# Per-chunk loads of Q, K and a second K copy in an attention loop, with GpSimd copying the queries inside SBUF

### What is the reference?

```python
s_b = einsum('bhtd,bhnd->bhtn', q, k_c) / scale         # k_c: compressed blocks
out_c = softmax(where(c_ok, s_b, NEG)) @ v_c            # "C"
_, top_idx = top_k(where(c_ok, s_b, NEG), 4)            # 4 blocks per query
out_s = softmax(causal q.k over the 4 chosen blocks) @ v_s    # "S"
wmask = (abs(i - j) <= 32) & (i >= j)
out_l = softmax(where(wmask, q @ k.T / scale, NEG)) @ v       # "L"
out = (g0 * out_c + g1 * out_s + g2 * out_l) @ Wo
# beside it: top-2 of 8 experts, capacity 2048 rows, two matmuls with relu
x = x + out + ffn
```

### What was edited?

The queries in QX no longer come from DRAM: GpSimd copies the chunk's 96 x 512 queries from Q, 2 to 6 times over, with one tensor_copy per step (queries_of). The head's loads are 13 pieces (four each of Q, K and W, and C, the compressed part of K), each issued when its own region of the buffer is no longer read (step_after) and counted on a semaphore of its group (piece_group); TensorE waits for a group at the step that first reads it, instead of for the whole head. The order strings of all five engines and their starting points are new; SyncE's now start at step -2 for the mask rows (g) where they started at step 2, so its window begins half a window earlier against the other engines. The semaphores "landed", one set per phase before, are shared by all phases.

```diff
@@ -183,8 +184,35 @@
 
-PIECES_H = 12
-LOAD_COPIES = 2
+EVEN_HEAD = [("Q", 0), ("Q", 1), ("Q", 2), ("Q", 3), ("W", 0), ("W", 1), ("C", 0), ("K", 0), ("K", 1), ("K", 2), ("K", 3), ("W", 2),
+             ("W", 3)]
+ODD_HEAD = [("Q", 3), ("K", 3), ("W", 3), ("Q", 2), ("K", 2), ("W", 2), ("Q", 1), ("K", 1), ("W", 1), ("Q", 0), ("K", 0), ("C", 0),
+            ("W", 0)]
+
+
+def rises(s):
+
+    return s % BODY < NC
+
+
+def step_after(s, t, k):
+
+
+    last = {"Q": k, "C": NC - 1, "K": NC - 1, "W": min(k + 1, NC - 1)}[t] if rises(s) else {"C": NC - 1}.get(t, NC - 1 - k)
+    return s - 2 * NC + last + 1
+
+
+def piece_group(rising, t, k):
+
+
+    if rising:
+        return "W%d" % k if t == "W" else "R%d" % k
+    if t == "W":
+        return "W%d" % min(k + 1, NC - 1)
+    return "R%d" % (k if t == "Q" else NC - 1)
+
+
+GROUP_SIZES = {up: collections.Counter(piece_group(up, t, k) for t, k in order) for up, order in ((True, EVEN_HEAD), (False, ODD_HEAD))}
 
@@ -201,25 +229,25 @@
             "SP g": [("augdma", s, k) for k in copies], "SP t": [("store", s)],
-            "SP q": [("qload", s, k) for k in range(0, copies_of(c), LOAD_COPIES)],
-            "SP h": [("hload", s, n) for n in range(PIECES_H)] if s % NC == 0 else []}[eng + " " + letter]
+            "POOL q": [("qload", s)],
+            "SP h": [("hload", s, t, k) for t, k in (EVEN_HEAD if rises(s) else ODD_HEAD)] if s % NC == 0 else []}[eng + " " + letter]
 
...
 ORDER = {
-    "PE": ("ruuuvrruruurrrguururrvurrurruurrvkruruurrururuvrrugururvrurkuuruvrurururruuruvrrruuurrvurugruukuvrru"
-            "urururvrrvrurrururukururruuruvrgruuurvurrguuurvkkruururuguvrrruurururruvurrurvkruururruugvurrurruruu"
-            "rgvrurukrurururruvrr",
-            {"r": (3, 5), "u": (0, 0), "v": (-1, 0), "g": (2, 0), "k": (4, 0)}),
-    "ACT": ("eeeseeegeeeeseeekeeeeeesgeeeeekeeeeeeeeseeeeegkeeeeeeeseeeekeeeeegeeeegeeekkeeeegeseeeeeeekeeeeegees"
-            "eeegeekeeees",
-            {"e": (0, 0), "s": (-1, 0), "g": (2, 0), "k": (4, 0)}),
-    "DVE": ("rrrrrrrmrrrrrrrrrfrrrrrrrrcrrrrmrrrrrrrfrrrcrrrrmcrrrrrmrrfrrrrrrrrrcfrrmrrrrfrccrrmrrrrrrrfmrrrrrcr"
-            "rfrrrrrrmrrrrrrrcrrf",
-            {"r": (3, 5), "m": (3, 0), "f": (3, 0), "c": (4, 0)}),
-    "POOL": ("xxmafcmafcmchamfhacfmafccmafmafcmacfx",
-            {"x": (0, 0), "m": (3, 0), "a": (3, 0), "f": (3, 0), "c": (4, 0), "h": (4, 0)}),
-    "SP": ("hhhhhhthhhhhhgggtgtqqqggggtqqqggqqtqqgggggghhhhhhhhhhhhggggqggggqttggqgqtgqgqg",
-            {"h": (4, 0), "t": (-2, 0), "g": (2, 0), "q": (3, 0)}),
+    "PE": ("uuugvrurururruurrrvrurururuurrkvrurruuurvrrururugruurvrurruurvruurrururururukvrruururrvrurguururvrku"
+            "ururruvrrururuurrurvurruruugkrvururruukuvruuurgvurrruurukugurrvrrruuurrrvuruukruvrgruururruurvrrruuu"
+            "rgurvrurkuurruruvurr",
+            {"u": (0, 0), "g": (2, 0), "v": (-1, 0), "r": (3, 5), "k": (4, 0)}),
+    "ACT": ("seeegeeseeeeesekeeeeeeseegeeeeeeeeeeeeekseeeegeeekeeeeeeeeeesegkeeeeeeekeegeeeekgeeeseeeekeeegeeeees"
+            "egeeeekeeeee",
+            {"s": (-2, 0), "e": (0, 0), "g": (2, 0), "k": (4, 0)}),
+    "DVE": ("mrrrrrrrrrrrrrrcrrfrrrrrrrmrrrrrrrrrrrrfrrrrrcrrmrrrcrrrfrrrrmrrrrrrrfcrrmrcrrfmrrrrcrrfrrrrrrrmrcrr"
+            "rrfrrrrrmrrrrrrfrcrr",
+            {"m": (3, 0), "r": (3, 5), "c": (4, 0), "f": (3, 0)}),
+    "POOL": ("qmafcqqhqmacxfmqaqfcxmacfqmacfmacfmahcxfmcaqf",
+            {"q": (1, 0), "m": (2, 0), "a": (2, 0), "f": (2, 0), "c": (3, 0), "h": (4, 0), "x": (0, 0)}),
+    "SP": ("hggghgtghttgghghhhhhhhghtgtgggggggttghghhhggggghhhhhhggggghthhgh",
+            {"h": (4, 1), "g": (-2, 1), "t": (-5, 0)}),
 }
@@ -888,8 +916,8 @@
         filled = sem("b_filled")
-        kq_in = [sem(f"b_kq_in{i}") for i in range(2)]
-        qx_in = [sem(f"b_qx_in{i}") for i in range(4)]
+        piece_in = [{g: sem(f"b_in{i}_{g}") for g in GROUP_SIZES[i == 0]} for i in range(2)]
+        qx_ok = [sem(f"b_qx_ok{i}") for i in range(4)]
         aug_in = [[sem(f"b_aug_in{i}_{n}") for n in range(3)] for i in range(4)]
@@ -923,7 +951,6 @@
         consts_total = 16 * (len(consts) + 4)
-        LOADS = PIECES_H * 16
         HEADS_W = 2
@@ -939,9 +966,11 @@
 
-        def loads_through(w, r):
-            f = lambda c: len(range(0, copies_of(c), LOAD_COPIES))
-            return w * (16 * (f(SEQ[r % 4]) + f(SEQ[r % 4 + 4]))) + 16 * through_fourth(r, f)
+        def copied_through(w, r):
+            return w * (BODY // 4) + r // 4 + 1
+
+        def pieces_through(w, r, g):
+            return (w + r // BODY + 1) * (16 * GROUP_SIZES[rises(r)][g])
 
@@ -969,32 +998,22 @@
 
-        landed = {e: sem(f"b_landed_{e}") for e in "PDTS"}
+        landed = d["landed"]
         blk = ctx.enter_context(nc.Block())
...
         def _(sp):
-            def head_load(w, r, n):
+            def head_load(w, r, t, k):
 
                 p, head = r // NC % 2, w * HEADS_W + r // NC
-                t, k = divmod(n, PIECES_H // 3)
-                dst, src = (Q[p], K[p], KW[p])[t], d["qp_d" if t == 0 else "kp_d"][bass.ds(head, 1), :, :].rearrange("o r t -> r o t")
-                lo, hi = k * CH, TK if t == 1 and k == NC - 1 else (k + 1) * CH
-                if n == 0:
-                    wait(sp, s_full, units_before(w, r - NC))
-                    land(sp, landed["S"])
-                sp.dma_start(dst[0:QK, lo:hi].unsqueeze(1), src[:, :, lo:hi]).then_inc(kq_in[p], 16)
-
-            def step_load(w, r, k):
-
-                c, m, head = chunk_of(r), r % 4, w * HEADS_W + r // NC
-                n = min(LOAD_COPIES, copies_of(c) - k)
-                q = d["qp_d"][bass.ds(head, 1), :, c * CH:(c + 1) * CH].rearrange("o r t -> r o t").to_broadcast([QK, n, CH])
-                if k == 0:
-                    wait(sp, s_full, units_before(w, r - 3))
-                    land(sp, landed["S"])
-                sp.dma_start(QX[m][0:QK, k * CH:(k + n) * CH].rearrange("p (k t) -> p k t", k=n), q).then_inc(qx_in[m], 16)
+                dst = {"Q": Q, "K": K, "C": K, "W": KW}[t][p]
+                src = d["qp_d" if t == "Q" else "kp_d"][bass.ds(head, 1), :, :].rearrange("o r t -> r o t")
+                lo, hi = (T, TK) if t == "C" else (k * CH, (k + 1) * CH)
+                n = step_after(r, t, k)
+                wait(sp, s_full, units_before(w, n - 1) + 1 if t == "Q" else units_before(w, n))
+                land(sp, landed["S"])
+                sp.dma_start(dst[0:QK, lo:hi].unsqueeze(1), src[:, :, lo:hi]).then_inc(piece_in[p][piece_group(rises(r), t, k)], 16)
 
@@ -1022,9 +1041,7 @@
                     if it[0] == "hload":
-                        head_load(w, it[1], it[2])
-                    elif it[0] == "qload":
-                        step_load(w, it[1], it[2])
+                        head_load(w, *it[1:])
                     elif it[0] == "augdma":
@@ -1055,8 +1072,8 @@
                 q0 = c * CH
-                if s % NC == 0 and (kind == "scs" or kind == "loc" and r == 0):
-                    pe.wait_ge(kq_in[p], (w + s // BODY + 1) * LOADS)
+                if kind == "scs" or kind == "loc" and r == 0:
+                    pe.wait_ge(piece_in[p]["R%d" % c], pieces_through(w, s, "R%d" % c))
                 if kind == "scs":
@@ -1093,14 +1110,16 @@
 
-                c, p, m, v = chunk_of(s), s // NC % 2, s % 4, before(s, units_of) + u
+                c, p, m, v = chunk_of(s), s // NC % 2, s % 4, (before(s, units_of) + u) % UNITS_B
                 unit = units_before(w, s) + u
...
                 if u == 0:
-                    pe.wait_ge(qx_in[m], loads_through(w, s))
+                    pe.wait_ge(qx_ok[m], copied_through(w, s))
                 if u in first_units(c):
...
                     pe.wait_ge(aug_in[m][n], augs_through(w, s, n))
+                if u == 1 and "W%d" % c in piece_in[p]:
+                    pe.wait_ge(piece_in[p]["W%d" % c], pieces_through(w, s, "W%d" % c))
                 out, segs = S[slot_of(v)], banks_of(c)[u]
@@ -1180,7 +1199,7 @@
 
-                c, v = chunk_of(s), before(s, units_of) + u
+                c, v = chunk_of(s), (before(s, units_of) + u) % UNITS_B
                 g = group_of(u)
@@ -1349,6 +1368,16 @@
 
+            def queries_of(w, r):
+
+                c, m, p, n = chunk_of(r), r % 4, r // NC % 2, copies_of(chunk_of(r))
+                pool.wait_ge(piece_in[p]["R%d" % c], pieces_through(w, r, "R%d" % c))
+                land(pool, landed["P"])
+                wait(pool, s_full, units_before(w, r - 3))
+                land(pool, landed["P"])
+                pool.tensor_copy(QX[m][0:QK, 0:n * CH].rearrange("p (k t) -> p k t", k=n),
+                                 Q[p][0:QK, c * CH:(c + 1) * CH].unsqueeze(1).to_broadcast([QK, n, CH])).then_inc(qx_ok[m], 1)
+
             def rows_of(w):
@@ -1378,6 +1407,8 @@
                         values_of(w, it[1])
+                    elif it[0] == "qload":
+                        queries_of(w, it[1])
                     elif it[0] == "rows":
@@ -1797,6 +1828,7 @@
```

(10 more changed lines are left out.)

### Where does the old version spend its time?

The page is one execution under the profiler, slowest core; times in us unless marked ns, Lnnn a source line. Parts: engine busy times, 40 slices in busy tenths (PEclk is TensorE's granted clock), DMA queues, the critical chain, the costliest instruction groups (busy, mean ns, idle before and its releaser), DMA issues. The chain is left out here.

```text
span 4303.0 us, 96676 instructions
## 1 busy us (share of the span) xinstructions
PE 3772.2 (88%) x24596; PEld 2145.5 (50%) x24916; DVE 2593.9 (60%) x7568; ACT 2283.3 (53%) x4381; POOL 1497.8 (35%) x3256
## 2 busy tenths in 40 slices
PE   8999358998998998998999999988959999999943
PEld 6666124444444444444444444444436666666632
DVE  3333756887887887887887888877722222222233
ACT  2222146777877777777877777777821122112200
POOL 2222133444444444444444444434411111111056
PEclk9889588999999999999999999999979999999976
DMA  5454294444444443444444443344455454444466
GB/s 169 157 166 156 62 61 115 121 115 109 123 121 109 115 122 106 116 123 110 119 120 114 113 124 108 112 112 108 110 130 157 144 152 139 146 149 146 138 200 206
DMA packets 505303, 551.45 MB, mean 128 GB/s; under 512 B 109008, under 2 KB 400912, under 8 KB 505040
## 3 DMA queue, kind: packets, MB, share of 16 engines
q1 hardware_dynamic: 488464, 514.66, 44.1%
q0 software_dynamic: 16576, 34.17, 3.0%
HBM read 329.20 MB, written 187.92 MB: 120 GB/s over the span
## 5 line engine op out<-in xcount | busy, mean ns | idle before, releaser
L1191 ACT ACTIVATE b_pr<-b_scores 128x512 f32<-128x512 f32 (+1 forms) x2816 | 1495.6, 593 | 286.3 <-PE b_scores L1120 169.7
L1239 DVE TENSOR_REDUCE b_bm<-b_ring 128x32 f32<-128x512 f32 (+3 forms) x2560 | 1424.0, 604 | 207.3 <-PE b_ring L1080 180.2
L1080 PE MATMUL b_ring<-b_k,b_q 96*128 96x512 bf16 (+3 forms) x2560 | 836.1, 361 | 144.7 <-DVE b_bm L1239 121.1
L1141 PE MATMUL b_acc_sel<-b_pr,b_vh 128*32 128x512 f32 (+3 forms) x5120 | 763.3, 557 | 0.0
L1120 PE MATMUL b_scores<-b_qx,b_k 128*128 128x512 bf16 (+3 forms) x2336 | 707.8, 353 | 4.0 <-ACT b_pr L1191 2.0
L1612 ACT ACTIVATE c_hT<-c_bank,c_b 128x512 f32<-128x512 f32 x256 | 175.9, 687 | 726.1 <-PE c_bank L1581 726.1
L1320 POOL TENSOR_SCALAR b_aug<-b_rep 128x192 bf16<-128x192 f32 (+3 forms) x256 | 364.1, 1422 | 390.4 <-DVE b_rep L1263 381.4
L1080 PEld LDWEIGHTS b_ring<-b_k,b_q 96*128 96x128 bf16 x2560 | 230.1, 98 | 536.8 <-DVE b_bm L1239 307.4
L1581 PE MATMUL c_bank<-c_xT,c_w 128*128 128x512 f32 x1024 | 450.2, 598 | 9.4 <-DVE c_xT L1620 9.3
L1591 PE MATMUL c_bank<-c_w,c_hT 128*128 128x256 f32 x2048 | 450.6, 381 | 0.0
L1591 PEld LDWEIGHTS c_bank<-c_w,c_hT 128*128 128x128 f32 x2048 | 387.2, 190 | 55.1
(11 more groups left out here) (174 smaller groups left out, 4901.9 us busy)
## 6 DMA issues: line engine op xcount, KB each, us to landing
b_qx<-qp_d SPq DMA_DIRECT2D x448, 192.0 KB, 3.1
accS_d<-b_accS_s SPq DMA_DIRECT2D x192, 256.0 KB
accB_d<-b_accB_s SPq DMA_DIRECT2D x256, 128.0 KB
b_qx<-b_stage SPq DMA_DIRECT2D x960, 32.0 KB, 1.8
c_ac<-accS_d SPq DMA_DIRECT2D x104, 256.0 KB
qp_d<-a_qpart SPq DMA_DIRECT2D x192, 128.0 KB
kp_d<-a_kpart SPq DMA_DIRECT2D x192, 128.0 KB
b_q<-qp_d SPq DMA_DIRECT2D x256, 96.0 KB, 2.0
```

Source lines behind the costliest of these rows:

```text
L1080: i = pe.matmul(out[:, 0:n], Q[p][0:QK, q0 + r * P:q0 + (r + 1) * P], K[p][0:QK, kk * CH:kk * CH + n], start=True, stop=not edge)
L1141: i = pe.matmul(out, VH[p][:, j, :], pr, start=value_starts(c)[g, kind, j, q], stop=False, tile_position=(0, col), skip_group_check=True)
L1191: act.activation(PR[gpar][:, at:at + wd], S[slot_of(v)][:, 0:wd], ACT.Exp).then_inc(exp_ok, 1)
L1239: dve.tensor_reduce(bm[par][:, r, 32 * kk:32 * kk + n // G], out[:, 0:n].rearrange("p (n g) -> p n g", g=G), AX.X, ALU.max).then_inc(reduc ...
```

### How long did it take before?

| | |
|---|---|
| time, median of 3 runs | 4314.47 us (4312.63 to 4319.37) |
| profiled execution: its time, its span | 4304.87 us, 4303.0 us |
| PE busy | 3772.2 us (88%) |
| DVE busy | 2593.9 us (60%) |
| ACT busy | 2283.3 us (53%) |
| POOL busy | 1497.8 us (35%) |
| DMA, q1 share of 16 engines, MB | 44.1%, 514.66 |
| DMA issues b_qx<-qp_d | 448 of 192.0 KB and 64 of 96.0 KB |
| DMA issues b_q, b_kw, b_k<-kp_d | 256, 256 and 192 of 96.0 KB, 64 of 120.0 KB |

### What was expected?

The prediction took TensorE to bound the attention loop, busy 76 of 84 us per window. Its terms, -45 (head's loads), -20 (loop entry), -25 (VectorE) and +10 us (copies), summed to -80 us: about 4235 us, range 4150 to 4325 us.

### Faster or slower?

The edit saved 3.4% of the run time.

The changed kernel takes 4166.39 us (median of 4 runs, 4160.95 to 4176.73) against 4314.62 us before in the same comparison: a ratio of 0.9658, 95% interval 0.9646 to 0.9671, or 148 us less. The profiled execution has a span of 4174.9 us.

A forecast was written before the change was run, and what follows sets the result against it.

The forecast's parts named there:

- the largest term of the sum: TensorE's wait at a head's first ring tile for the last of the head's loads, nearly all removed: -45 us.
- the stall at the loop's entry: TensorE's single 59.7 us wait entering the attention loop, blamed on SyncE's slow gate stores, partly hidden by its earlier window: -20 us.
- the term that was a guess: Ring tiles in the attention loop waiting for VectorE's reductions, 118.6 us from 700 to 3200 us; new orders take some: -25 us.
- The first step: In a steady attention window TensorE bounds the kernel, busy 76 of 84 us; only its 7 or 8 idle microseconds can be won.
- The step that failed: Most idle time in TensorE's attention window was put on two waits: VectorE's reductions, 118.6 us, and the head's loads, 48.3 us.
- Waits for the head's loads: At a head's first ring tile, waiting piece by piece with earlier issue removes nearly all of 48.3 us: -45 us.
- Waits for VectorE: TensorE's ring tiles waiting for VectorE's reductions in the attention loop; the new orders may take some: -25 us.
- GpSimd's copies: Added query copies per attention window, 15,360 elements at about 1.5 ns, 23 us, one copy some 4.6 us: +10 us.
- The way to a slower kernel: Copies delay the selection chain, one 4.6 us copy per window reaching TensorE: 138 us, about 4370 us; chance of slower 0.21.

### Why was the prediction right in sign and range, and wrong on the cause?

The forecast was 4235 us, a gain of 80 us; measured were 148 us, 4166 us, within the range of 4150 to 4325 us but nearly twice the gain. That the range held is in good part luck: the largest term of the sum brought about nothing, the stall at the loop's entry stayed, the copies cost nothing that can be seen, and the term that was a guess came out three times as large, with a term for the clock that the sum did not have. The first step holds: TensorE bounds the attention, and the gain is made of its idle time (and, as it turned out, of its clock).

**The main cause is not what the change is named for.** In the kernel before, GpSimd ended each window (one pass of the attention's loop) with a scatter into a table in DRAM and began the next with the copy that overwrites the scatter's row numbers. The copy waited 5.4 us at the boundary looked at (125.4 us in 22 waits, 5.7 us on average) for the scatter to land; behind it the masks came late, VectorE waited 4.9 us for the sum made from them, TensorE 3.9 us for VectorE, and then ran for over 5 us at a granted clock of 0.50, the lower of its two levels. With only that copy and the two scatters of a window moved apart in GpSimd's order, and the old loads, the kernel took 4180.5 us: 134 of the 148 us. The step that failed is where the prediction looked for the gain: it saw VectorE's 5.2 us wait for GpSimd only as a chain that more copies could delay, did not ask what GpSimd itself was waiting for, and put the largest term on the head's loads.

**Term by term.**

- Waits for the head's loads, forecast -45 us: the wait went (38.5 us from 900 to 2700 us before, none after), but 47.6 us of waits for the mask rows (the choice of blocks, put under the queries by DMA) came in the same stretch. Net about nothing. With the queries loaded by DMA again and all else as changed the kernel took 4181.0 us, as much as with the moved scatters alone; so loads by chunk and the other new orders, as they stand, add nothing measurable beside that. When TensorE was made to wait for whole heads in the changed kernel, it took 4449.7 us, with 131.6 us in 21 waits for loads in 1800 us: the new issue order depends on the waiting by chunk, which is another thing than a gain by it. Why the mask rows come late once per window was not tried.
- Waits for VectorE, forecast -25 us by a guess: this was the large term. They fell from 82.3 to 24.4 us in 1800 us, that is from 3.7 to 1.0 us per window (windows of 80.47 and 76.08 us), about 80 us over the loop. The granted clock of the steady loop rose from 0.97 to 0.99, which the prediction had no term for; two hundredths of an 80 us window are some 1.6 us, or 48 us over the loop, a rough figure. TensorE's busy time in the whole execution says the same: 3772.2 us before and 3723.9 us after, 48.3 us less for the same 24,596 matmuls. The 80 and the 48 us make up most of the loop's 132. The Trainium skill ("TensorE: Matmul & The Clock Gate", Part 1, "What's actually happening") says that the array has a cold and a warm clock, 1.2 and 2.4 GHz, and that its recent activity decides between them; the trace agrees, with 0.50 right after the stand of 3.9 us and 1.00 again from 1632 us.
- GpSimd's copies, forecast +10 us: mis-sized in both steps. A copy of 3,072 elements took 2.74 us, not 4.6, since the increase from 1,024 to 3,072 elements is 1.71 us, 0.83 ns per element; the 1.5 ns holds for the copy of 272 elements alone (411 ns), where the fixed part weighs more (about 0.18 us by the same copies); the copy of 72 elements (291 ns), which the prediction names beside it, cost 4.0 ns per element. All query copies of a window take 14.3 us, not 23, and VectorE's wait for the sum did not grow; it fell to 0.2 us. Doing without the copies, by DMA loads, was 15 us slower, if anything (4181.0 against 4166.4 us).
- The stall at the loop's entry, forecast -20 us: its cause was named rightly and its change was not. It stayed at 60.0 us (59.7 before) and only moved from the head's loads to the mask rows, because SyncE's earlier window puts these behind the stores of the gates: SyncE stood 39.6 us at the three stores and 19.1 us at the next load before it issued the mask rows (in the kernel before 37.6 us at the stores and 22.9 us at the next four loads, ahead of the load that TensorE waited for). With the stores issued at the end of the attention the longest wait there is 3.2 us, but the first wait of the next phase grew from 30.3 to 85.0 us.

**The way to a slower kernel** that the prediction named, one query copy more in VectorE's wait for GpSimd's sum and 4370 us, did not happen, but the chain is as tight as it supposed: with the scatters back at the window's ends in the changed kernel, a query copy of 1.5 us joined them ahead of the masks, VectorE waited 10.8 us per time (236.7 us in 22 waits), and the kernel took 4422.0 us.

On the length of a wait like GpSimd's: the Trainium skill ("DMA: Bandwidth & Descriptors", "Anatomy of one DMA — SWDGE (gpsimd) path") gives the fixed cost of such a DMA as about 2.0 us, most of it the time until the write is confirmed, and calls HBM, the chip's DRAM, the slowest target. The trace is longer and decides here: the scatter's issue ended at 1610.8 us and the copy went on at 1616.2 us, 5.4 us. What the wait is made of no run here shows.

### What carries over to other kernels?

When an engine that is far from busy makes a busy one wait, read its timeline at that moment and see what it waits for itself: here an engine busy for 44% of a window cost the kernel 134 us by having its scatters, and the wait for them, at the seam of the loop. Put the reuse of a DMA's source as far behind the DMA as the order allows, above all at the seam between two loop iterations, which is easily not looked at. And when a change brings new orders along with a new mechanism, try the order alone before crediting the mechanism.

### What did the runs show of the hardware?

GpSimd copies bf16 between SBUF tiles at 0.83 ns per element per partition beyond the first 1,024 elements (1035 ns), and VectorE's reductions of 128x512 took no longer beside these copies (684 ns on average, 683 before). A GpSimd scatter to DRAM, 128 rows of one int32, needs about 1.0 us to issue, and then GpSimd's next instruction, which waits for it, went on 5.7 us later on average (22 waits, the longest 7.4 us). Three stores of 4-byte elements, 32 KB each, kept SyncE 39.6 us at their issue and 19.1 us at that of the next DMA, long enough for a 60 us stand of TensorE; other queues' DMAs were not tried.
